# Row panels of the adjacency matrix in 4 MB transfers through two slots, in place of 2 MB halves through four

### Which function is being tuned?

```python
def _layernorm(x, axis=-1, eps=1e-05):
    m = jnp.mean(x, axis=axis, keepdims=True)
    v = jnp.var(x, axis=axis, keepdims=True)
    return (x - m) / jnp.sqrt(v + eps)

def reference(x, adj, L0_gnn_W, L0_gnn_b):    # x 8192x256, adj 8192x8192, W 256x256, b 256, float32
    ...
    def _L0_gnn_ref(x, adj, W, b):
        ...
        EPS = 1e-08
        deg = adj.sum(axis=1)
        dis = (deg + EPS) ** (-0.5)
        a_norm = dis[:, None] * adj * dis[None, :]
        h = a_norm @ x
        return h @ W.T + b
    x = _layernorm(x + _L0_gnn_ref(x, adj, L0_gnn_W, L0_gnn_b), axis=-1)
    return x
```

### Which lines change?

Each far panel but the last comes in one transfer of 4 MB, 32 KB per partition, into one of two slots in the same space; ScalarE sums its left 4096 columns and VectorE its right 4096. The last panel keeps its five widths. The ring becomes a plan of positions in columns: a transfer waits until what it would overwrite has been summed, and until at most four are in flight. ScalarE now scales the features of panel j-1 ahead of its first sum of panel j, not behind it. The lines of the diff that carry this:

```diff
--- before.py
+++ after.py
@@ -41,12 +41,11 @@
 DEG_EPS = 1e-8
 NORM_EPS = 1e-5
 
-CHUNKS = 2
-CHUNK = N // CHUNKS
-
-
-LAST_WIDTHS = (CHUNK, CHUNK // 2, CHUNK // 4, 3 * CHUNK // 16, CHUNK // 16)
-SLOTS = 4
+SIDE_BY_SIDE = 1
+CHUNK = N
+LAST_WIDTHS = (N // 2, N // 4, N // 8, 768, 256)
+RING = 2 * CHUNK
+IN_FLIGHT = 4
 LEAD = 8
 TOGETHER = 4
 COL_SLOTS = LEAD // TOGETHER + 1
@@ -64,28 +63,70 @@
 PAIR = 2
 
 
-def chunks_of(j):
-
-    widths = LAST_WIDTHS if j == FAR - 1 else (CHUNK,) * CHUNKS
-    starts = [sum(widths[:c]) for c in range(len(widths))]
-    return [(j * CHUNKS + c, start // CHUNK, slice(start % CHUNK, start % CHUNK + width))
-            for c, (start, width) in enumerate(zip(starts, widths))]
+def widths_in_stream():
+
+    steady = ((FAR - 1) * N) // CHUNK
+    left = (FAR - 1) * N - steady * CHUNK
+    return [CHUNK] * steady + [left] * (left > 0) + list(LAST_WIDTHS)
+
+
+def row_plan():
+
+    plan, at = [], 0
+    for width in widths_in_stream():
+        if at % RING + width > RING:
+            at += RING - at % RING
+        plan.append((width, at % RING, at + width))
+        at += width
+    return plan
+
+
+def segments():
+
+    found, column = [], 0
+    for n, (width, at, _) in enumerate(PLAN):
+        end = column + width
+        while column < end:
+            part = min(end - column, N - column % N)
+            found.append((n, column // N, at, part))
+            column, at = column + part, at + part
+    return found
+
+
+PLAN = row_plan()
+SEGMENTS = segments()
+
+
+def segments_of(j):
+
+    return [i for i, segment in enumerate(SEGMENTS) if segment[1] == j]
+
+
+def segments_until(j):
+
+    return segments_of(j)[-1] + 1
+
+
+def segments_freed_before(n):
+
+    first = n
+    while first > 0 and PLAN[n][2] - PLAN[first - 1][2] + PLAN[first - 1][0] <= RING and n - first + 2 <= IN_FLIGHT:
+        first -= 1
+    return sum(segment[0] < first for segment in SEGMENTS)
+
+
+MOST_SEGMENTS = max(len(segments_of(j)) for j in range(FAR))
 
 
 def columns_added_by(j):
 
     return min(j + 6, FAR - TOGETHER) if j < FAR - LEAD - 1 else min(FAR - TOGETHER + 2 * (j - FAR + LEAD + 2), FAR)
-
-
-def chunks_until(j):
-
-    return chunks_of(j)[-1][0] + 1
 
 
 def build_program():
     nc = bass.Bass("TRN2", target_bir_lowering=False)
 
-    rows = nc.dram_tensor("rows", [FAR, P, N], F32, kind="ExternalInput").ap()
+    rows = nc.dram_tensor("rows", [-(-FAR // SIDE_BY_SIDE), P, SIDE_BY_SIDE * N], F32, kind="ExternalInput").ap()
     own_colx = nc.dram_tensor("own_colx", [OWN_LOADS, P, OWN // OWN_LOADS, COLX], F32, kind="ExternalInput").ap()
     far_colx = nc.dram_tensor("far_colx", [FAR // TOGETHER, P, TOGETHER * COLX], F32, kind="ExternalInput").ap()
     tail_xt = nc.dram_tensor("tail_xt", [P, TAIL, HALVES, P], F32, kind="ExternalInput").ap()
@@ -101,7 +142,7 @@
         def sem(name):
             return ctx.enter_context(nc.semaphore(name))
 
-        row_ring = sb("row_ring", [P, SLOTS, CHUNK])
+        row_ring = sb("row_ring", [P, RING])
         col_ring = sb("col_ring", [P, COL_SLOTS, TOGETHER * COLX])
         own = sb("own", [P, OWN, COLX])
         col_sum = sb("col_sum", [P, OWN_ROWS])
@@ -113,7 +154,7 @@
         bias_sb = sb("bias_sb", [P, D])
         xt_sb = sb("xt_sb", [P, TAIL, HALVES, P])
         tail_y = sb("tail_y", [P, TAIL, D])
-        sums = sb("sums", [P, FAR, 1 + 2 * len(LAST_WIDTHS)])
+        sums = sb("sums", [P, FAR, 1 + 2 * MOST_SEGMENTS])
         deg = sb("deg", [P, OWN + FAR])
         dis = sb("dis", [P, OWN + FAR])
         root = sb("root", [P, OWN])
@@ -146,7 +187,7 @@
             return ps[:, h * (OWN_ROWS // BANK):(h + 1) * (OWN_ROWS // BANK), :]
 
         own_in = [sem(f"own_in{i}") for i in range(OWN_LOADS)]
-        rows_in = [sem(f"rows_in{s}") for s in range(SLOTS)]
+        rows_in = [sem(f"rows_in{s}") for s in range(IN_FLIGHT)]
         cols_in = [sem(f"cols_in{s}") for s in range(COL_SLOTS)]
         consts_in = sem("consts_in")
         consts_made = sem("consts_made")
@@ -202,7 +243,7 @@
 
         def rows_landed(n):
 
-            return rows_in[n % SLOTS], 16 * (n // SLOTS + 1)
+            return rows_in[n % IN_FLIGHT], 16 * (n // IN_FLIGHT + 1)
 
         def col_landed(j):
             return cols_in[j // TOGETHER % COL_SLOTS], 16 * (j // TOGETHER // COL_SLOTS + 1)
@@ -215,13 +256,17 @@
             for i in range(OWN_LOADS):
                 per = OWN // OWN_LOADS
                 sp.dma_start(own[:, i * per:(i + 1) * per, :], own_colx[i, :, :, :]).then_inc(own_in[i], 16)
-            for j in range(FAR):
-                for n, half, columns in chunks_of(j):
-                    if n >= SLOTS:
-                        sp.wait_ge(act_summed, n - SLOTS + 1)
-                        sp.wait_ge(dve_summed, n - SLOTS + 1)
-                    sp.dma_start(row_ring[:, n % SLOTS, 0:columns.stop - columns.start], rows[j, :, half * CHUNK + columns.start:half * CHUNK + columns.stop])\
-                        .then_inc(rows_in[n % SLOTS], 16)
+            group, column = 0, 0
+            for n, (width, at, _) in enumerate(PLAN):
+                freed = segments_freed_before(n)
+                if freed > 0:
+                    sp.wait_ge(act_summed, freed)
+                    sp.wait_ge(dve_summed, freed)
+                sp.dma_start(row_ring[:, at:at + width], rows[group, :, column:column + width])\
+                    .then_inc(rows_in[n % IN_FLIGHT], 16)
+                column += width
+                if column == SIDE_BY_SIDE * N:
+                    group, column = group + 1, 0
             for g, (first, last) in enumerate(BATCHES):
                 sp.wait_ge(act_normalised, sum(len(panels) for panels in ACT_NORMS[:g + 1]))
                 sp.wait_ge(dve_normalised, g + 1)
@@ -303,8 +348,8 @@
                 load_cols(g)
 
             def sum_chunk(j, c):
-                n, _, columns = chunks_of(j)[c]
-                part = row_ring[:, n % SLOTS, 0:(columns.stop - columns.start) // 2]
+                n, _, at, width = SEGMENTS[segments_of(j)[c]]
+                part = row_ring[:, at:at + width // 2]
                 act.wait_ge(*rows_landed(n))
                 act.activation(part, part, ACT.Copy, accum_out=sums[:, j, 1 + 2 * c:2 + 2 * c])\
                     .then_inc(act_summed, 1)
@@ -325,13 +370,13 @@
                     act.activation(own_x(t), own_x(t), ACT.Copy, scale=dis[:, t:t + 1]).then_inc(own_x_scaled, 1)
 
             for j in range(FAR):
-                for c in range(len(chunks_of(j))):
-                    sum_chunk(j, c)
+                for c in range(len(segments_of(j))):
                     if c == 0 and j > 0:
                         scale(j - 1)
+                    sum_chunk(j, c)
                     if c == 0 and j == OWN_AT:
                         scale_own()
-                    if j == H_AT and c == CHUNKS - 1:
+                    if j == H_AT and c == len(segments_of(j)) - 1:
                         act.wait_ge(h_done, H_BANKS)
                         act.activation(h_t[:, 0, :].rearrange("p (i n) -> p i n", n=BANK), h_ps_half(0), ACT.Copy).then_inc(h_read[0], 1)
                 if (j + 7) % TOGETHER == 0 and LEAD <= j + 7 < FAR:
@@ -363,22 +408,21 @@
             dve.tensor_copy(bias_sb[:, :], bias_ps).then_inc(bias_ready, 1)
 
             def sum_chunk(j, c):
-                n, _, columns = chunks_of(j)[c]
-                width = columns.stop - columns.start
+                n, _, at, width = SEGMENTS[segments_of(j)[c]]
                 dve.wait_ge(*rows_landed(n))
-                dve.tensor_reduce(sums[:, j, 2 + 2 * c:3 + 2 * c], row_ring[:, n % SLOTS, width // 2:width],
+                dve.tensor_reduce(sums[:, j, 2 + 2 * c:3 + 2 * c], row_ring[:, at + width // 2:at + width],
                                   AX_X, ALU.add).then_inc(dve_summed, 1)
 
             def degree(j):
-                dve.wait_ge(act_summed, chunks_until(j))
-                dve.wait_ge(dve_summed, chunks_until(j))
-                dve.tensor_reduce(deg[:, OWN + j:OWN + j + 1], sums[:, j, 0:1 + 2 * len(chunks_of(j))],
+                dve.wait_ge(act_summed, segments_until(j))
+                dve.wait_ge(dve_summed, segments_until(j))
+                dve.tensor_reduce(deg[:, OWN + j:OWN + j + 1], sums[:, j, 0:1 + 2 * len(segments_of(j))],
                                   AX_X, ALU.add).then_inc(deg_done, 1)
 
             for j in range(FAR):
-                for c in range(len(chunks_of(j))):
+                for c in range(len(segments_of(j))):
                     sum_chunk(j, c)
-                    if j == H_AT and c == CHUNKS - 1:
+                    if j == H_AT and c == len(segments_of(j)) - 1:
                         dve.wait_ge(h_done, H_BANKS)
                         dve.tensor_copy(h_t[:, 1, :].rearrange("p (i n) -> p i n", n=BANK), h_ps_half(1)).then_inc(h_read[1], 1)
                 degree(j)
```

### What did one profiled run look like?

One profiled execution on the slowest core, in us unless ns is written; L12 is line 12 of the kernel. 1 busy time (PEld: TensorE's weight loads), 2 busy tenths in 40 slices (PEclk: granted clock), 3 DMA queues, 4 the chain that ended last, 5 costly groups with the idle time before them and its releaser, 6 DMA issues.

```text
span 839.7 us, 3054 instructions; the slowest of 8 cores (834.7 to 839.7 us)
## 1 busy us (share of the span) xinstructions
PE 369.3 (44%) x614; PEld 158.9 (19%) x614; DVE 280.3 (33%) x196; ACT 256.2 (31%) x307; POOL 193.7 (23%) x137
## 2 busy tenths in 40 slices
PE   0205253443544443525334434334252345269785
PEld 0102121111211111212111211111121112134364
DVE  0233342333333324324323233233243242343444
ACT  0122332333333323323323233233233242353344
POOL 0793211221211212121212121122112121440001
PEclk9857656665756676756657666857667676769988
DMA  8999999999999999999999999999999999999992
GB/s 250 336 334 333 343 334 340 336 338 342 339 341 338 343 341 343 336 342 337 341 340 340 344 341 338 341 341 341 338 336 340 337 340 340 343 343 340 346 339 105
DMA packets 19750, 278.35 MB, mean 331 GB/s; under 512 B 2193, under 2 KB 2322, under 8 KB 3346
## 3 DMA queue, kind: packets, MB, share of 16 engines
q1 hardware_dynamic: 17424, 241.18, 84.8%
q10 hardware_dynamic: 2306, 36.96, 13.0%
HBM read 277.09 MB, written 1.05 MB: 331 GB/s over the span
## 4 chain that ended last, share of the span: by engine, by line
DMA 87%; DVE 8%; another core or an unknown queue 1%; issue 1%; PE 1%; ACT 0%; SPq 0%; DVEq 0%; POOLq 0%; ACTq 0%
DMA row_ring<-rows 87%; DVE sums L369 8%; PE ps L493 1%; DVE res_mean L387 0%; DVE res_mean L389 0%; DVE stats L405 0%; SPq L217 0%; POOLq L97 0%; DVEq L368 0%; ACT row_ring L309 0%; ACT squares L341 0%; ACT res L346 0%; SPq L222 0%; ACT tail_y L319 0%
## 5 line engine op out<-in xcount | busy, mean ns | idle before, releaser
L443 PE MATMUL ps<-col_ring 128*128 128x512 f32 x424 | 311.4, 903 | 431.0 <-ACT col_ring L319 431.0
L369 DVE TENSOR_REDUCE sums<-row_ring 128x1 f32<-128x2048 f32 (+2 forms) x115 | 256.4, 2230 | 512.5 <-DMA row_ring<-rows 512.3
L309 ACT ACTIVATE row_ring<-row_ring 128x2048 f32<-128x2048 f32 (+2 forms) x115 | 214.5, 1865 | 534.0 <-DMA row_ring<-rows 533.9
L443 PEld LDWEIGHTS ps<-col_ring 128*128 128x128 f32 x424 | 121.4, 301 | 619.7 <-issue 619.7
L252 POOL TENSOR_TENSOR dis<-deg,minus_half 128x1 f32<-128x1 f32 x56 | 32.7, 584 | 610.1 <-DVE deg L375 610.1
L248 POOL TENSOR_TENSOR col_sum<-col_sum,col_ring 128x1024 f32<-128x1024 f32 x56 | 131.0, 2339 | 1.0
L443 PE MATMUL ps<-own 128*128 128x512 f32 x64 | 27.6, 592 | 0.0
L319 ACT ACTIVATE col_ring<-col_ring,dis 128x256 f32<-128x256 f32 x53 | 26.1, 493 | 1.0 <-POOL dis L252 1.0
L309 ACT ACTIVATION_READ_ACCUMULATOR row_ring<-row_ring 128x1 f32 x115 | 21.4, 186 | 0.0
L453 PE MATMUL ps<-wt_sb,xt_sb 128*128 128x256 f32 x12 | 5.4, 636 | 28.0 <-DVE wt_sb L358 28.0
L443 PEld LDWEIGHTS ps<-own 128*128 128x128 f32 x64 | 12.2, 190 | 15.3 <-issue 15.3
(11 more groups left out here) (41 smaller groups left out, 46.5 us busy)
## 6 DMA issues: line engine op xcount, KB each, us to landing
row_ring<-rows SPq DMA_DIRECT2D x111, 2048.0 KB, 24.9
col_ring<-far_colx ACTq DMA_DIRECT2D x13, 2560.0 KB, 19.1
own<-own_colx SPq DMA_DIRECT2D x2, 2560.0 KB, 18.4
col_ring<-far_colx ACTq DMA_DIRECT2D x1, 2176.0 KB, 17.6
row_ring<-rows SPq DMA_DIRECT2D x1, 1024.0 KB, 19.3
out<-res SPq DMA_DIRECT2D x4, 256.0 KB, 2.4
row_ring<-rows SPq DMA_DIRECT2D x1, 512.0 KB, 14.3
xt_sb<-tail_xt ACTq DMA_DIRECT2D x1, 384.0 KB
```

The costliest lines, as they stand in the source:

```text
L309: act.activation(part, part, ACT.Copy, accum_out=sums[:, j, 1 + 2 * c:2 + 2 * c])\
L369: dve.tensor_reduce(sums[:, j, 2 + 2 * c:3 + 2 * c], row_ring[:, n % SLOTS, width // 2:width], AX_X, ALU.add).then_inc(dve_summed, 1)
L443: ins = pe.matmul(h_ps(h, i), x[:, h * P:(h + 1) * P], columns[:, i * BANK:(i + 1) * BANK], start=first, stop=last)
```

### How long did it take before?

| | |
|---|---|
| median of 3 runs | 841.54 us (840.68 to 842.57) |
| profiled execution | 841.26 us |
| its span, slowest core | 839.7 us (cores 834.7 to 839.7) |
| bytes moved by that core | 278.35 MB, mean 331 GB/s |
| busy: TensorE, VectorE, ScalarE, GpSimd | 369.3, 280.3, 256.2, 193.7 us |
| chain that ended last | DMA 87%, VectorE 8%, TensorE 1% |

### Faster or slower?

Run time went up by 1.7%.

The changed kernel took 855.29 us (853.0 to 856.44) against 841.11 us for the kernel before in the same runs: a ratio of 1.0174, with a 95% interval of 1.0153 to 1.0196. It is 14.2 us slower. Its profiled execution took 854.45 us, the span of its slowest core, core 3, is 852.7 us.

What follows compares the result with a forecast made beforehand. The prediction took the stream of rows from memory to bound the kernel, kept its steady rate and took about 1 us off the end: 841.5 - 1 = 840.5 us, range 834 to 848.

Steps and rivals of the forecast that it cites:

- The stream bounds the kernel: From 42 to 798 us the row stream from memory, at 338 to 341 GB/s and DMA share 1.00, sets the time.
- At an unchanged 340 GB/s that buys nothing: Row stream: half as many transfers and 32 KB runs save nothing, as issue and landing are hidden behind the queue.
- My one doubt about it: Row stream, faster side: 32 KB runs might read at 343 instead of 340 GB/s, 7 us less, 834 us; faster 0.38.
- The sums are hidden: Whole-panel sums, 4.6 us on VectorE and 3.8 on ScalarE side by side, fit within some 14 us per panel.
- The way to the slower side, engines that run dry in each panel: Stream lead often exceeds the spare 7.7 us; leading engines run dry in 55 panels, adding 5 to 10 us; slower 0.28.
- 1 us back at the end, because a tighter ring lets fewer engines run ahead of the others: From 819 to 826.5 us, at only 141 GB/s: capped lead leaves bandwidth to lagging engines, about 1 us back.
- those pieces: End of the kernel behind the last row pieces: 0.2 to 0.7 us each, as before.

### Why was the prediction wrong?

The main cause of the loss is the order in which the row stream walks the memory. By halves, a transfer took 16 KB of every 32 KB and left the neighbouring 16 KB to the next transfer. By whole panels it takes both in one sweep, and in that order the same bytes came at 331 to 335 GB/s instead of 338 to 341. Three comparisons show it. With the place in memory, the 16 KB runs and the refill by whole panels kept, the kernel took 842.03 us when it read a panel's left halves and then its right ones, and 853.58 when it read both halves of a row together, on one chip; there the size of a transfer differs too, two of 2 MB against one of 4 MB. The other two comparisons keep every transfer, run and wait, and change only where the rows lie. Panels read by halves took 835.12 us with the halves of a transfer packed next to each other and 829.3 with them 32 KB apart, on one chip; on another the packed halves took 843.94 us beside 832.16 for the kernel before. With the rows of the changed kernel 36 KB apart instead of 32 KB it took 844.97 us instead of 855.29 (the kernel before took 840.56 and 841.11 beside them), so the place of the rows alone gives back 10 of the 14 us.

- **The stream bounds the kernel: right.** The DMA share is 1.00 before and after, and VectorE waited 526.6 us for rows. By 798 us the slowest core had moved 5.0 MB less than before, 14.9 us at the lower rate, which accounts for the 14.2 us.
- **"At an unchanged 340 GB/s that buys nothing": this step failed.** I counted bytes and bytes in flight, and took the rate as a property of the stream that the new order of addresses leaves alone. My one doubt about it was that longer runs might read faster, at 343 GB/s. The rate fell by 2% instead, and that accounts for the outcome. The length of the run is not what did it: 4 MB transfers cut into 16 KB runs still took 853.58 us.
- **The sums are hidden: right.** They took 4.42 us on VectorE and 3.62 on ScalarE, for the 4.6 and 3.8 that I took. With refill and sums by whole panels but the transfers by halves, the kernel took 842.03 us beside 840.56 on one chip and 829.3 beside 829.62 on another.
- **The way to the slower side, engines that run dry in each panel: wrong in its mechanism, and too small.** I gave it 5 to 10 us, about 848 us; the kernel took 855.29. Between 42 and 798 us the engines didn't run dry (DMA share 1.00), they read more slowly.
- **1 us back at the end, because a tighter ring lets fewer engines run ahead of the others: right, and hidden by the loss.** The landings of a transfer's sixteen parts drew together, from a median of 5.9 to 9.8 us by core to 3.9 to 4.8. In the 20 us up to the last landing the engines lost 4.6 us of reading before and 3.4 after, and 2.3 with the same two slots and each panel read by halves (299 GB/s in these 20 us, 338 from 42 to 798 us). From the sum of the last pieces to the end of the span it took 13.2 us before and 12.8 after, which I had taken as unchanged. I put those pieces at 0.2 to 0.7 us each; the line I read that from has 0.74 us for two of them together.

The Trainium skill, on the page "DMA: Bandwidth & Descriptors", section "Latency and other measured facts", gives for copies between memory tensors of 128 rows of 16 KiB a rate that falls from 207 GB/s with rows 512 KiB apart to 103 with rows 4 MiB apart, and 214 with 4 KiB of padding added to that. It names a few KiB of padding or a contiguous layout as the remedy, and calls the cause, streams that meet on the same memory channels, an inference. On the padding these runs agree, at a distance of 32 KB: 10 of 14 us came back. On the contiguous layout they differ: rows of 16 KB with no gap between them lost 0.7 to 1.4%, where the same rows 32 KB apart lost at most 0.4%.

What stays open is why this order is slow. One sweep over neighbouring 16 KB isn't slow in itself: whole rows 36 KB apart were read in one sweep too and lost only 0.5%, and with rows 64 KB apart, so with a gap between them, 1.5% were lost (845.55 us beside 832.16). The padding also makes the tensor an eighth larger, which may move other buffers; packing the halves keeps its size. No run looked at banks or channels. A rest of up to 0.4% with two slots and panels read by halves on one chip, and of 0.5% with the padding, wasn't taken apart either.

### What carries over to other kernels?

When a kernel is bound by the rate of a stream at a DMA share of 1.00, the order of addresses is a term of the sum like the bytes: with bytes, slots and waits kept, the place of the rows alone moved the time by some 1.2% here in one pair of kernels and by 0.7% in another. Larger transfers and longer runs bought nothing beyond 2 MB and 16 KB here. Before the waits are blamed, compare GB/s by stretch at equal DMA share, and test the order by moving the data in memory with the transfers untouched: a padded distance between rows is a change of three lines.

### What did the runs show of the hardware that I had not expected?

The length of a run changes how two queues share the DMA engines. The column transfers kept their size, 2.5 MB, and took 25.5 us to land beside row runs of 32 KB, and 19.1 and 19.7 us beside runs of 16 KB. So it is on every core of every kernel here: 24.9 to 25.8 us in the three with row runs of 32 KB, 18.6 to 20.0 in the seven with runs of 16 KB. The row queue took a larger share when its runs were longer.

The loss differs by pairs of cores. The spans by core of the changed kernel's profiled execution:

```profile
core 0: 852.2 us, clock 0.709
core 1: 851.8 us, clock 0.705
core 2: 850.9 us, clock 0.700
core 3: 852.7 us, clock 0.706
core 4: 847.8 us, clock 0.710
core 5: 849.6 us, clock 0.712
core 6: 839.5 us, clock 0.713
core 7: 842.7 us, clock 0.719
```

Cores 6 and 7 finish near the time of before, the others 8 to 13 us later. From 42 to 798 us these two read at 338 and 337 GB/s, the other six at 333 or 334. In another execution it was cores 0 and 1 (840.0 and 837.1 us, the others 847.0 to 854.4), and in yet another no pair was spared (848.9 to 851.2 us). The Trainium skill, on the page "HBM Reference", section "Specifications (TRN2)", states that two cores share one memory domain of some 716 GB/s. The trace stays below that limit: 2 x 340 is 680 GB/s before. A pair that loses and a pair that doesn't run the same program, so how the two streams of a pair meet in their memory seems to matter; that is argued from these spans and wasn't tried.

The kernel before took 841.11, 840.56, 832.16 and 829.62 us in the four sets of runs, the last three on three chips. A difference of 1% between two kernels says little unless both ran on the same one.
